# Four tiles in place of two for the x rows and the feature-major rows of the first node stage

## The diff under test

The tiles b.xb and b.h1T become rings of four (`GATHERED` is 4). The x-row load waits for L616 of the block two earlier, in place of L611 of it. ScalarE's L1269 waits for the products of the block four earlier in place of two; its wait for the store of the block two earlier stays. SyncE's loop is unrolled by four in place of two, so that the ring's index is a constant.

```diff
@@ -332,12 +332,12 @@
         b.hT = tile2()
         b.f = [tile(), tile()]
         b.y2T = tile()
-        b.xb = tile2()
+        b.xb = [tile() for _ in range(GATHERED)]
         b.z2 = tile()
         b.y3 = tile2()
         b.x1 = tile2()
         b.z4 = tile()
-        b.h1T = tile2()
+        b.h1T = [tile() for _ in range(GATHERED)]
         b.xl, b.xr = tile2(), tile2()
         b.ln = [norm_tiles(f"b_ln{k}") for k in range(4)]
         b.mv = sb("b_mv", [P, 3, LANES, 2])
@@ -494,8 +494,8 @@
                 if active(g):
                     k = parity(g)
                     if since(g, 2):
-                        eng.wait_ge(b.y3_ready, total(back(g, 2), 3))
-                    eng.dma_start(b.xb[k], t["x"][bass.ds(at(g, W), W), :].rearrange("(p j) f -> p (j f)", p=P)).then_inc(b.xb_in[k], 16)
+                        eng.wait_ge(b.y3_ready, part(back(g, 2), 3, 1))
+                    eng.dma_start(b.xb[ring(g, GATHERED)], t["x"][bass.ds(at(g, W), W), :].rearrange("(p j) f -> p (j f)", p=P)).then_inc(b.xb_in[k], 16)
                 g = back(s, 6)
                 if active(g):
                     k = parity(g)
@@ -508,8 +508,8 @@
                     eng.wait_ge(b.lr_ready, total(g, 2))
                     eng.dma_start(xl_d[r, :].rearrange("(p j) f -> p (j f)", p=P), b.xl[k]).then_inc(b.lr_out[k], 16)
                     eng.dma_start(xr_d[r, :].rearrange("(p j) f -> p (j f)", p=P), b.xr[k]).then_inc(b.lr_out[k], 16)
-                    eng.dma_start(h1T_d[:, r], b.h1T[k]).then_inc(b.h1T_out[k], 16)
-            steps(eng, B_LAGS, b_step, unroll=2)
+                    eng.dma_start(h1T_d[:, r], b.h1T[ring(g, GATHERED)]).then_inc(b.h1T_out[k], 16)
+            steps(eng, B_LAGS, b_step, unroll=4)
 
             wait_node_stores(eng)
 
@@ -608,12 +608,12 @@
                         eng.wait_ge(b.ln[3].applied, total(back(g, 2), LANES))
                     eng.tensor_tensor(lanes(b.y3[k]), lanes(b.z2), rows[:, 1:2, :].to_broadcast([P, LANES, P]), ALU.mult).then_inc(b.y3_ready, 1)
                     eng.wait_ge(b.y3_ready, part(g, 3, 2))
-                    eng.tensor_tensor(b.y3[k], b.y3[k], b.xb[k], ALU.add).then_inc(b.y3_ready, 1)
+                    eng.tensor_tensor(b.y3[k], b.y3[k], b.xb[ring(g, GATHERED)], ALU.add).then_inc(b.y3_ready, 1)
                 g = back(s, 3)
                 if active(g):
                     k = parity(g)
                     eng.wait_ge(b.xb_in[k], slot(g, 16))
-                    eng.tensor_tensor(lanes(b.xb[k]), lanes(b.xb[k]), rows[:, 2:3, :].to_broadcast([P, LANES, P]), ALU.add).then_inc(b.y3_ready, 1)
+                    eng.tensor_tensor(lanes(b.xb[ring(g, GATHERED)]), lanes(b.xb[ring(g, GATHERED)]), rows[:, 2:3, :].to_broadcast([P, LANES, P]), ALU.add).then_inc(b.y3_ready, 1)
             all_steps(B_LAGS, b_step)
             wait_node_stores(eng)
 
@@ -1263,10 +1263,11 @@
                 g = back(s, 6)
                 if active(g):
                     eng.wait_ge(b.turned4, total(g, 1))
-                    if since(g, 2):
-                        eng.wait_ge(b.lr, total(back(g, 2), 2))
+                    if since(g, GATHERED):
+                        eng.wait_ge(b.lr, total(back(g, GATHERED), 2))
+                    if since(g, 2):
                         eng.wait_ge(b.h1T_out[parity(g)], slot(back(g, 2), 16))
-                    eng.activation(b.h1T[parity(g)], bank[6][:, :], ACT.Relu, bias=cols[:, 6:7], scale=cols[:, 5:6]).then_inc(b.h1_ready, 1)
+                    eng.activation(b.h1T[ring(g, GATHERED)], bank[6][:, :], ACT.Relu, bias=cols[:, 6:7], scale=cols[:, 5:6]).then_inc(b.h1_ready, 1)
                 eng.wait_ge(b.widened, total(s, 2))
                 if since(s, 1):
                     eng.wait_ge(b.ready, total(back(s, 1), 3))
@@ -1471,7 +1472,7 @@
                     for n in range(2):
                         for j in range(LANES):
                             q = slice(j * P, (j + 1) * P)
-                            mm = eng.matmul(bank[6 + n][:, q], b.h1T[parity(g)][:, q], wlr[:, n, :], start=True, stop=True)
+                            mm = eng.matmul(bank[6 + n][:, q], b.h1T[ring(g, GATHERED)][:, q], wlr[:, n, :], start=True, stop=True)
                         mm.then_inc(b.lr, 1)
                 g = back(s, 3)
                 if active(g):
```

## The computation

```python
# layer 0, node part (out: the aggregated messages of the edge pass)
attn_out = out + x @ Wskip.T + bskip
h = _layernorm(x + attn_out, ln1_g, ln1_b)
f = leaky_relu(h @ W1.T + b1, 0.01) @ W2.T + b2
y = _layernorm(h + f, ln2_g, ln2_b)
x = _layernorm(x + y)                      # x rows are added again here
# layer 1, node part
h = relu(_layernorm(x) * gamma + beta)     # the feature-major rows h1T
xl = h @ W_l + b_l
xr = h @ W_r + b_r
```

## Where the time went without the edit

| | |
|---|---|
| median of 3 runs | 3952.92 us (3937.98 to 3958.98) |
| profiled execution: its own time, its span | 3957.12 us, 3955.3 us |
| PE, DVE, ACT, POOL busy | 2856.5, 2522.5, 2056.9, 2689.3 us |
| granted TensorE clock, mean | 0.774 |

### Its profile

How to read it: one execution, slowest core, us unless ns; L and a number is a source line. 1 busy time by engine, 2 the same in 40 slices (tenths; PEclk the granted TensorE clock), 3 DMA queues, 4 the chain that set the end, 5 groups by cost and what they waited for, 6 DMA issues and landing times. The chain is left out here.

```text
span 3955.3 us, 61960 instructions
## 1 busy us (share of the span) xinstructions
PE 2856.5 (72%) x11423; PEld 2028.3 (51%) x11423; DVE 2522.5 (64%) x11340; ACT 2056.9 (52%) x6533; POOL 2689.3 (68%) x2654
## 2 busy tenths in 40 slices
PE   5888888888687777777777766666676767355554
PEld 4677677767455545455554545555555555222221
DVE  5777777777655555454555545656565656588887
ACT  1233233233276666666666654444444444377777
POOL 5777777777465555556555547777777777577774
PEclk8999999999798999999999975555555555677676
DMA  3444444444334444444444433333333333366665
GB/s 91 138 132 139 139 131 138 132 138 139 121 123 138 142 149 136 144 149 149 137 142 149 140 126 103 100 106 99 106 99 106 100 106 100 113 196 195 199 202 166
DMA packets 265286, 529.89 MB, mean 134 GB/s; under 512 B 58189, under 2 KB 60945, under 8 KB 264993
## 3 DMA queue, kind: packets, MB, share of 16 engines
q1 hardware_dynamic: 189585, 371.09, 27.5%
q0 software_dynamic: 75408, 156.24, 15.1%
HBM read 293.21 MB, written 233.89 MB: 133 GB/s over the span
## 5 line engine op out<-in xcount | busy, mean ns | idle before, releaser
L632 POOL DMA_INDIRECT arena<-xl_d,srcs x392 | 407.5, 1040 | 135.8 <-issue 118.6
L661 POOL DMA_INDIRECT arena<-gat_d,a_lasti x392 | 395.3, 1008 | 133.3 <-issue 128.7
L565 POOL DMA_INDIRECT arena<-in_x,srcs x392 | 376.1, 959 | 144.3 <-issue 144.0
L570 POOL DMA_INDIRECT arena<-in_x,dsts x392 | 386.7, 987 | 119.6 <-issue 97.3
L687 ACT ACTIVATE arena<-arena,b_nbias,b_rstd 128x128 f32<-128x128 f32 x1176 | 464.3, 506 | 4.9 <-DVE b_nbias L970 4.9
L632 POOL DMA_INDIRECT arena<-xr_d,dsts x392 | 375.1, 957 | 119.5 <-issue 79.9
L1536 PE MATMUL bank<-att,arena 128*128 128x4 f32 x784 | 224.4, 357 | 320.0 <-ACT arena L1319 320.0
L1536 PEld LDWEIGHTS bank<-att,arena 128*128 128x128 f32 x784 | 209.6, 327 | 474.3 <-ACT arena L1319 474.3
L598 POOL DMA_INDIRECT arena<-agg_d,a_lasti x392 | 375.1, 957 | 106.8 <-issue 92.1
L1474 PE MATMUL bank<-wlr,arena 128*128 128x128 f32 x1568 | 269.0, 342 | 208.0 <-ACT arena L1269 208.0
L609 POOL TENSOR_TENSOR arena<-arena,rows 128x512 f32<-128x512 f32 x98 | 124.4, 1270 | 403.0 <-ACT arena L687 402.9
(11 more groups left out here) (237 smaller groups left out, 7665.7 us busy)
## 6 DMA issues: line engine op xcount, KB each, us to landing
state_d<-arena SPq DMA_DIRECT2D x98, 520.0 KB
gat_d<-arena SPq DMA_DIRECT2D x98, 272.0 KB, 2.3
agg_d<-arena SPq DMA_DIRECT2D x98, 256.0 KB
arena<-in_xT SPq DMA_DIRECT2D x98, 256.0 KB, 4.4
arena<-in_x SPq DMA_DIRECT2D x98, 256.0 KB
x_d<-arena SPq DMA_DIRECT2D x98, 256.0 KB
xl_d<-arena SPq DMA_DIRECT2D x98, 256.0 KB
xr_d<-arena SPq DMA_DIRECT2D x98, 256.0 KB
```

The source lines that it names most:

```text
L565: eng.indirect_dma_start(a.xs[ring(s, GATHERED)][:, j * P:(j + 1) * P], None, t["x"][:, :], bass.IndirectOffsetOnAxis(ap=srcs[:, at_col + ...
L570: eng.indirect_dma_start(a.xd[ring(s, GATHERED)][:, j * QCOL:j * QCOL + P], None, t["x"][:, :], bass.IndirectOffsetOnAxis(ap=dsts[:, at_co ...
L632: eng.indirect_dma_start(buf[ring(s, GATHERED)][:, j * P:(j + 1) * P], None, tab[:, :], bass.IndirectOffsetOnAxis(ap=col[:, at_col + j:at_ ...
L661: eng.indirect_dma_start(d.g[s % 4][:, j * GROW:(j + 1) * GROW], None, gat_d[:, :], bass.IndirectOffsetOnAxis(ap=a.lasti[:, n:n + 1].bitca ...
```

## Expected

The first node stage, about 1,250 of 3,955 us, was taken as bound by a loop through four engines and a DMA queue. From 12.7 to 10.4 us over about 96 blocks saves 220 us: 3,730 us, between 3,640 and 3,815.

## Timing with the edit

The kernel now needs 7.3% less time.

The changed kernel takes 3663.12 us, median of 4 runs (3658.88 to 3666.0), against 3952.85 us for the kernel before in the same comparison: a ratio of 0.927, 95% interval 0.924 to 0.930, or 290 us less. The profiled execution took 3662.64 us with a span of 3660.8 us.

What follows compares the result with a forecast made beforehand.

Steps and rivals of the forecast that it cites:

- The loop through SyncE's queue, the store and ScalarE: First node stage: four engines and a DMA queue form a loop setting the block's period, 12.7 us; ScalarE's L1269 idles 3.66 us.
- the prediction's path: First node stage: L611, feature-major store issued last behind the load, L1269, products, normalisation, L609, then the next L611.
- The four feature-major tiles remove nothing: ScalarE's L1269 keeps its wait for the store two blocks back, so these tiles were claimed to gain nothing.
- SyncE would then be held by the x1 store: After the change SyncE runs ahead until this store; the feature-major store lands some 4 us before ScalarE asks.
- long done: SyncE's load L498 would wait for an addition one block older, claimed to have finished well before.
- The new period: First node stage after the change: 10.4 us a block, 2.3 us less for about 96 blocks, 220 us.
- PE's 9.7 us a block: PE's work remaining per block, from the 900 us window before the change; the largest of the engines' sums.
- 0.7 us for dependences: Allowance for dependences between engines, normalisation statistics above all, keeping the period above PE's sum, at 10.4 us.
- The way to a slower result: PE's denser stream granted the lower clock throughout: about 16 us a block, near 4,270 us; chance of slower 0.03.

## Afterwards

### Why the prediction was right in kind and short in size

**The main cause of the measured outcome.** SyncE issues its transfers in program order. Before the change its x-row load waited for GpSimd's y3 addition (L611) of the same step, and the feature-major store stood behind it. ScalarE needed that store, two blocks old, before it could go on to the work that leads to the next L611. The change lets the load wait for GpSimd's bias addition (L616) a step earlier, the store lands 4.4 us before ScalarE asks, ScalarE's wait for it of 3.9 us a block is gone, and a block takes 9.73 us in place of 12.7: 2.97 x 98 = 291 us, against 290 measured. With the old wait alone put back, and all the new tiles kept, the kernel took 3952.38 us, as before the change.

**The loop through SyncE's queue, the store and ScalarE: right.** Two other cuts of the same loop gave the whole gain too. With two tiles of each kind and the x-row load issued behind the stores, 3666.95 us; with the load as before and ScalarE waiting for the store four blocks back instead of two, 3664.52 us. In that last kernel SyncE's queue is still held by GpSimd's y3 addition, and the xl, xr and x1 stores with it, so none of those closes the loop.

Two details of the prediction's path were wrong, without consequence for its sum. The feature-major store is the fourth of the five issues behind the load, the last of them being the next step's load of xT. And the prediction led the path from ScalarE's L1269 through PE's products (L1474) to GpSimd's L609. The products are not on it:

```profile
1904.62 0.78 ACT L1269 ACTIVATE arena<-bank,cols 128x512 f32<-128x512 f32 x1 [3.27 <-DMA h1T_d<-arena]
...
1908.14 1.27 POOL L609 TENSOR_TENSOR arena<-arena,rows 128x512 f32<-128x512 f32 x1 [3.22 <-ACT arena L687]
...
1920.49 1.27 POOL L609 TENSOR_TENSOR arena<-arena,rows 128x512 f32<-128x512 f32 x1 [3.61 <-ACT arena L687]
```

From L1269 to L609 it is 3.52 us in both blocks (the second L1269 starts at 1916.97), though the products took 3.68 us in the first and 2.05 in the second. L609 waits for ScalarE's normalisation (L687), which stands behind L1269 in ScalarE's own order.

**The four feature-major tiles remove nothing: right.** With two of them the kernel took 3664.3 us. As the change stands, the wait for the store two blocks back was kept, so no more than two of the four tiles ever hold rows that are not yet stored.

**SyncE would then be held by the x1 store, which needs ScalarE's previous block: wrong, without consequence.** In all 72 waits of the 700 us window it is still the x-row load that is held, now by L616 at the end of GpSimd's previous step. L616 is not "long done"; it is early enough.

**The new period: the term that was mis-sized.** The prediction took PE's 9.7 us a block from the window of before, added 0.7 us for dependences and came to 10.4 us, so to 3,730 us; 9.73 us a block and 3,663 us were measured. The 0.67 us make 66 of the 70 us by which the time came out lower. The 0.7 us for dependences were not far off; PE's sum was, being 632.14 / 72 = 8.8 us in the window after. The 9.7 us held matmuls at the lower of the clock's two levels (1.2 and 2.4 GHz): the granted clock was 0.92 while PE idled for ScalarE in every block, and is 1.00 now that it idles less; sixteen products for xl and xr, which took 3.68 us in one block before and 2.05 in the next, take 1.95 us. The Trainium skill, "TensorE: Matmul & The Clock Gate", section "What's actually happening", says that the throttled state is the default and that activity releases it. The traces agree: two useless products a block, put where PE stood idle, raised the clock of the old kernel from 0.92 to 1.00 as well. PE's busy time there was 763.75 us in 900, or 10.8 us a block of 12.7; without the 1.9 us of the useless products that is 8.9. So the old kernel's own work takes 8.9 us at the full clock, and the clock accounts for nearly all of the error in the term.

That clock is not what the old loop cost: the same useless products saved only 10.5 us of 3952 (ratio 0.9973, 0.9959 to 0.9987). The faster PE counts now because the new period leaves PE little time to spare: 0.86 us more PE work a block made the changed kernel 46 us slower.

**What sets the period now.** The trace of the changed kernel reads as a loop over two blocks, and not as one engine's sum. ScalarE goes from L1274 (the square root) at 1714.49 to L1262 at 1721.82, 7.33 us of unbroken work. PE's L1466 starts 0.83 us behind an L1262 (1722.65 by the step of 9.43). From L1466 to VectorE's L985, which PE's L1484 releases, it is 1719.61 - 1713.22 = 6.39 us. From L985 through the statistics to the next L1274, at 1714.49 + 9.43 = 1723.92, it is 4.31 us. These make 18.86 us, twice 9.43. That the parts add up is by itself no proof, since every start comes again after 9.43 us. What makes them the limit is that no part has time to spare: the engines work without a break inside their parts, and L1466, L985 and L1274 stand idle (0.18, 1.89 and 0.50 us) until the part before them is done.

That this loop is the limit rests on the reading of the trace; no run settles it. A product done twice, 0.86 us more PE work a block, cost 0.47 us a block. A two-block loop would give 0.43, ScalarE's sum nothing, and PE's sum with no time to spare 0.86. But PE had some 0.3 us to spare in front of L1466 in every block, and the added work may just as well have filled that time and then made PE's own order the limit, which would give about 0.54. With the added work PE's wait for L1262, which the changed kernel has in all 72 blocks of a window, was left in 9 of some 69. So the run shows that PE's order is close behind the limit, and not how many blocks the loop spans.

The prediction named this kind of dependence, and the statistics in it, but guessed its length instead of adding it up. To the 9.43 us comes 0.30 us for the turn of the loop, which it did not have either.

**The way to a slower result: did not happen.** By the prediction's working, a denser PE stream held at the lower clock would have made 4,270 us. The clock went the other way, from 0.92 to 1.00.

### What to carry to other kernels

A wait in front of one transfer is a wait in front of all that the same engine issues behind it. When an engine stands at a store's landing, ask what held the store's issue rather than how many tiles there are: here the order of two transfers in the program was worth as much as two more tiles. To size what remains, walk the next loop through the engines from start to start in the timeline, count how many blocks it spans, and take PE's durations from blocks at the full clock. To test such a loop by added work, use more than one size: a single size cannot tell a loop over two blocks from an engine that had a little time to spare.

### What the runs showed of the hardware that was not expected

VectorE stops for 2.3 us at each turn of its loop of eight blocks, with no releaser that the profile shows: ten such stops in the stage, 23.4 us in all, and at each a block of 11.8 to 12.0 us in place of 9.43. The Trainium skill, "Runtime: NRT & Kernel Launch", section "Instruction fetch mechanics", says that a taken branch whose target is not in the pages already fetched has to wait for a fetch. The place of the stop, once in eight blocks, agrees with that; no run here took the branch away, so the cause stays open.

The stores' landing time hardly changed with the denser traffic: the feature-major store's median from issue to landing is 3.8 us at 144 GB/s before and 3.9 us at 189 GB/s after.
